# Layer norm in two halves, gate and up products before the router logits, and low-rank folds spread over the expert loop

**Profiler page.** How to read it: one execution, slowest core, us unless ns; L and a number is a source line. 1 busy time by engine, 2 the same in 40 slices (tenths; PEclk the granted TensorE clock), 3 DMA queues, 4 the chain that set the end, 5 groups by cost and what they waited for, 6 DMA issues and landing times. The chain is left out here.

```text
span 2586.5 us, 45678 instructions
## 1 busy us (share of the span) xinstructions
PE 2394.8 (93%) x16428; PEld 1923.7 (74%) x16428; DVE 1670.0 (65%) x3254; ACT 1270.9 (49%) x2618; POOL 498.5 (19%) x623
## 2 busy tenths in 40 slices
PE   6999999999999889999999998799997888899799
PEld 5988889888898776666666665588886667666587
DVE  6666665666666676656666565676675447677667
ACT  3554544545444436556655565343435223577543
POOL 3022010220111023212222110122212212321021
PEclk9999999999999899999999999899998878999899
DMA  2000000000000111001000000111101010011011
GB/s 64 17 4 16 20 4 16 4 16 20 4 0 1 39 33 33 22 24 28 20 20 22 17 17 1 38 48 49 43 31 25 15 44 15 21 25 36 21 44 42
DMA packets 37872, 61.96 MB, mean 24 GB/s; under 512 B 9280, under 2 KB 19600, under 8 KB 36560
## 3 DMA queue, kind: packets, MB, share of 16 engines
q1 hardware_dynamic: 37728, 60.03, 8.1%
HBM read 45.99 MB, written 1.05 MB: 18 GB/s over the span
## 5 line engine op out<-in xcount | busy, mean ns | idle before, releaser
L377 DVE TENSOR_REDUCE negmax<-PS 128x1 f32<-128x1024 f32 x128 | 156.8, 1225 | 193.0 <-PE PS L273 193.0
L357 ACT ACTIVATE PTH<-PS 128x512 fp32r<-128x512 f32 x256 | 139.2, 596 | 250.7 <-PE PS L290 250.7
L163 PE MATMUL PS<-XTH,WH 128*128 128x512 f32 x624 | 254.1, 407 | 7.9 <-POOL DL L902 4.0
L163 PE MATMUL PS<-XTL,WH 128*128 128x512 f32 x624 | 248.8, 399 | 0.0
L163 PE MATMUL PS<-XTH,WL 128*128 128x512 f32 x624 | 248.8, 399 | 0.0
L1981 DVE COPY PT<-PS 128x512 f32<-128x512 f32 (+3 forms) x176 | 93.9, 534 | 217.7 <-PE PS L2061 216.7
L1039 DVE SCALAR_TENSOR_TENSOR X<-PS,G,X 128x256 f32<-128x256 f32 x448 | 185.2, 476 | 3.6 <-PE PS L163 3.6
L934 ACT ACTIVATE HH<-HF 128x512 fp32r<-128x512 f32 x124 | 78.4, 632 | 196.0 <-DVE HF L1023 182.0
L389 DVE TENSOR_TENSOR PTL<-PS,PTH 128x512 fp32r<-128x512 f32 x256 | 163.9, 682 | 11.9 <-ACT PTH L357 11.9
L2061 PE MATMUL PS<-ident,probs 128*128 128x128 f32 x1152 | 158.7, 274 | 1.8 <-ACT PT L1873 1.8
L304 PE MATMUL PS<-PTH,VH 128*128 128x256 f32 x512 | 150.9, 295 | 1.9 <-DVE X L420 1.9
(11 more groups left out here) (319 smaller groups left out, 6871.8 us busy)
## 6 DMA issues: line engine op xcount, KB each, us to landing
raw<-f_wgu SPq DMA_DIRECT2D x54, 256.0 KB, 2.6
raw<-a_w SPq DMA_DIRECT2D x8, 1024.0 KB, 4.8
rawd<-f_wd SPq DMA_DIRECT2D x54, 128.0 KB, 2.5
rawo<-a_wo SPq DMA_DIRECT2D x16, 256.0 KB, 2.6
CH<-QH SPq DMA_DIRECT2D x32, 128.0 KB, 2.3
CL<-QL SPq DMA_DIRECT2D x32, 128.0 KB, 2.3
raw<-a_w SPq DMA_DIRECT2D x8, 384.0 KB, 3.0
WE<-f_w SPq DMA_DIRECT2D x1, 3072.0 KB, 12.9
```

Of the source, the lines that this page charges most:

```text
L163: mm = nc.tensor.matmul(out, a[la], b[rb], start=start and n == 0, stop=stop and n == len(parts) - 1)
L357: nc.scalar.activation(p.pt(p.units[n], j, nb), c.PS[:, T_BANK + m % 2, 0:nb * P] .rearrange("p (b q) -> p b q", q=P), ACT.Copy).then_inc( ...
L377: nc.vector.tensor_reduce(c.negmax[:, n % RING:n % RING + 1], unit_scores(c, p, n), AX.X, ALU.max, negate=True).then_inc(s.max, 1)
```

**Timings so far.**

- time, median of 3 runs: 2590.24 us (2590.11 to 2594.38)
- the profiled execution: 2588.67 us, its span 2586.5 us
- TensorE (PE) busy: 2394.8 us, 93%
- VectorE (DVE) busy: 1670.0 us, 65%
- ScalarE (ACT) busy: 1270.9 us, 49%
- GpSimd (POOL) busy: 498.5 us, 19%
- mean granted TensorE clock: 0.968

**Reference program.**

```python
x = x + _L0_attn_ref(_layernorm(x), ...)   # 16 heads of 128 + 64 rotary, dense
x = x + _L0_ffn_ref(_layernorm(x), ...)    # f0: quantised weights, silu(gate) * up, 6 chunks of 128
x = x + _L1_attn_ref(_layernorm(x), ...)   # a1: 32 query heads, 8 key heads, causal
x = x + _L1_ffn_ref(_layernorm(x), ...)    # f1: 32 experts + 2 shared, softmax router, top 6
x = x + _L2_attn_ref(_layernorm(x), ...)   # a2: linear attention with decay
x = x + _L2_ffn_ref(_layernorm(x), ...)    # f2: 8 experts, softmax router, top 2, low-rank parts
x = x + _L3_attn_ref(_layernorm(x), ...)   # a3: 16 heads of 16, causal
x = x + _L3_ffn_ref(_layernorm(x), ...)    # f3: 8 experts + 2 shared, sigmoid router, top 2

def _L2_ffn_ref(x, gate_weight, gate_lora_A, gate_lora_B, gate_up_proj, down_proj, ...):
    gate_delta = SCALING * (gate_lora_B @ gate_lora_A)
    router_logits = xf @ gate_weight.T + xf @ gate_delta.T
    probs = jax.nn.softmax(router_logits, axis=-1)
    routing_weights, selected = jax.lax.top_k(probs, TOP_K)
    routing_weights = routing_weights / routing_weights.sum(-1, keepdims=True)
    gup = jnp.einsum('th,eho->teo', xf, gate_up_proj)
    gup = gup + SCALING * jnp.einsum('ter,eor->teo', jnp.einsum('th,erh->ter', xf, gup_lora_A), gup_lora_B)
    gates, h = jnp.split(gup, 2, axis=-1)
    h = jax.nn.silu(gates) * h
    out = jnp.einsum('tei,eih->teh', h, down_proj)
    out = out + SCALING * jnp.einsum('ter,ehr->teh', jnp.einsum('tei,eri->ter', h, down_lora_A), down_lora_B)
```

**Patch.**

- Layer norm goes by halves of four tiles; the second half's statistics are taken before the first half is normalised. Consumers wait for two low parts before they work on the first 512 tokens, for four before the rest. Outside f2, the second half's transposes go to PSUM banks 4 and 5.
- In f1 and f3 `gate_up(0)` stands ahead of the logits, with its `product` ahead of the router's chain. Only the second `down` waits for the gates in f1; in f3 the spreading of the gates, ahead of the first `down`, still waits for them.
- In f2 only experts 0 and 1 are folded before the logits. Expert n/2+2 is folded in `down(n)` for even n, into banks 6 and 7, and VectorE adds it to `WE` after `add(n)`; `down(n+1)` waits for that. `WE` comes in four transfers with a semaphore each. The two gate-and-up products of a fold read rows 0 to 15 and 32 to 47 of `LO` and write two banks.

```diff
 def ln_vector(dve, nc, c, s):
 
-    for t in range(NT):
-        nc.vector.bn_stats(c.stats[:, t, :], c.X[:, t, :]).then_inc(s.stats, 1)
-    for t in range(NT):
-        dve.wait_ge(s.stats, t + 1)
-        nc.vector.bn_aggr(c.mv[:, t, :], c.stats[:, t, :]).then_inc(s.aggr, 1)
-    dve.wait_ge(s.aggr, NT)
-    nc.vector.tensor_scalar(c.var[:, :], c.mv[:, :, 1], LN_EPS, None, ALU.add).then_inc(s.var, 1)
-    dve.wait_ge(s.std, 1)
-    nc.vector.reciprocal(c.rstd[:, :], c.std[:, :]).then_inc(s.rstd, 1)
-    dve.wait_ge(s.rstd, 1)
-    for t in range(NT):
-        nc.vector.tensor_scalar(c.XN[:, t, :], c.X[:, t, :], c.mv[:, t, 0:1], c.rstd[:, t:t + 1],
-                                ALU.subtract, ALU.mult).then_inc(s.xn, 1)
+    def stats(h):
+        for t in range(4 * h, 4 * h + 4):
+            nc.vector.bn_stats(c.stats[:, t, :], c.X[:, t, :]).then_inc(s.stats, 1)
+
+    def variance(h):
+        for t in range(4 * h, 4 * h + 4):
+            dve.wait_ge(s.stats, t + 1)
+            nc.vector.bn_aggr(c.mv[:, t, :], c.stats[:, t, :]).then_inc(s.aggr, 1)
+        dve.wait_ge(s.aggr, 4 * h + 4)
+        nc.vector.tensor_scalar(c.var[:, 4 * h:4 * h + 4], c.mv[:, 4 * h:4 * h + 4, 1], LN_EPS, None,
+                                ALU.add).then_inc(s.var, 1)
...
+    def factor(h):
+        dve.wait_ge(s.std, h + 1)
+        nc.vector.reciprocal(c.rstd[:, 4 * h:4 * h + 4], c.std[:, 4 * h:4 * h + 4]).then_inc(s.rstd, 1)
+        dve.wait_ge(s.rstd, h + 1)
+
+    def normalise(h):
+        for t in range(4 * h, 4 * h + 4):
+            nc.vector.tensor_scalar(c.XN[:, t, :], c.X[:, t, :], c.mv[:, t, 0:1], c.rstd[:, t:t + 1],
+                                    ALU.subtract, ALU.mult).then_inc(s.xn, 1)
+
+    stats(0)
+    variance(0)
+    stats(1)
+    factor(0)
+    normalise(0)
+    variance(1)
+    factor(1)
+    normalise(1)
...
 def ln_scalar(act, nc, c, s):
     act.wait_ge(s.var, 1)
-    nc.scalar.activation(c.std[:, :], c.var[:, :], ACT.Sqrt).then_inc(s.std, 1)
-
-
-def xt_tensor(pe, nc, c, s):
+    nc.scalar.activation(c.std[:, 0:4], c.var[:, 0:4], ACT.Sqrt).then_inc(s.std, 1)
+    act.wait_ge(s.var, 2)
+    nc.scalar.activation(c.std[:, 4:8], c.var[:, 4:8], ACT.Sqrt).then_inc(s.std, 1)
+
+
+def xt_bank(b, far):
+
+    return b + 2 if far and b >= 2 else b
+
+
+def xt_tensor(pe, nc, c, s, far=True):
 
     for q in range(2):
         pe.wait_ge(s.xn, 4 * (q + 1))
         for k in range(KT):
             for j in range(4):
-                mm = nc.tensor.transpose(c.PS[:, 2 * q + k, j * P:(j + 1) * P],
+                mm = nc.tensor.transpose(c.PS[:, xt_bank(2 * q + k, far), j * P:(j + 1) * P],
                                          c.XN[:, 4 * q + j, k * P:(k + 1) * P], c.ident[:, :])
             mm.then_inc(s.xt, 1)
 
...
@@ -699,11 +723,10 @@
                 pe.wait_ge(q.loaded, 16 * (1 + len(q.consts)))
                 pe.wait_ge(q.masked, 2)
             xt_tensor(pe, nc, c, s)
-            pe.wait_ge(s.xth, 4)
-            pe.wait_ge(s.xtl, 4)
             def project(i, part):
 
                 pe.wait_ge(s.wl, WPARTS * (i + 1))
+                pe.wait_ge(s.xtl, 2 * (part + 1))
                 for t in range(4 * part, 4 * part + 4):
...
     def src(b, e):
@@ -869,6 +893,11 @@
             give_credit(sp, [s.h])
             for dst, a in small:
                 sp.dma_start(dst, a).then_inc(s.small, 16)
+            if folded:
+                for sem, e, n in ((s.we0, 0, 1), (s.we1, 1, 1), (s.we2, 2, 3), (s.we3, 5, 3)):
+                    sp.dma_start(WE[:, e:e + n, :], f.wgu[:, e:e + n, :]).then_inc(sem, 16)
+                for sem in (s.we0, s.we1, s.we2, s.we3):
+                    sp.wait_ge(sem, 16)
...
@@ -915,7 +944,7 @@
             def split_high(b, e, done):
 
                 if folded:
-                    act.wait_ge(s.foldw, 2 * C)
+                    act.wait_ge(s.foldw, 2 * (e + 1))
...
             ln_scalar(act, nc, c, s)
             if not folded:
                 split_high(0, 0, (None, 1))
-            xt_scalar(act, nc, c, s)
+            xt_scalar(act, nc, c, s, far=not folded)
+            if f.router and not folded:
+                unit(0, 0, 0)
             if f.router:
                 for h in range(2):
                     act.wait_ge(s.lf, h + 1)
@@ -944,7 +975,8 @@
                 f.router_scalar(act, nc, c, s, RW=RW, RWH=RWH, EX=EX, SC=SC, PR=PR, E=E, n_small=n_small)
             for b in range(0 if folded else 1, 2):
                 split_high(b, b, (None, 1))
-            unit(0, 0, 0)
+            if folded or not f.router:
+                unit(0, 0, 0)
...
-        def fold_vector(dve):
-
-            dve.wait_ge(s.small, 16 * n_small)
-            for e in range(C):
-                dve.wait_ge(s.fold, e + 1)
-                b = 4 + 2 * (e % 2)
-                for r, (lo, n) in enumerate(((0, GU), (GU, D))):
-                    nc.vector.scalar_tensor_tensor(out=WE[:, e, lo:lo + n], in0=c.PS[:, b + r, 0:n], scalar=LORA_SCALE,
-                                                   in1=WE[:, e, lo:lo + n], op0=ALU.mult, op1=ALU.add).then_inc(s.foldw, 1)
+        def fold_vector(dve, e):
+
+            dve.wait_ge((s.we0, s.we1, s.we2, s.we2, s.we2, s.we3, s.we3, s.we3)[e], 16)
+            dve.wait_ge(s.fold, e + 1)
+            b = 4 if e == 0 else 6
+            nc.vector.scalar_tensor_tensor(out=WE[:, e, 0:GU].rearrange("p (k n) -> p k n", k=KT), in0=c.PS[:, b:b + 2, 0:D],
+                                           scalar=LORA_SCALE, in1=WE[:, e, 0:GU].rearrange("p (k n) -> p k n", k=KT),
+                                           op0=ALU.mult, op1=ALU.add).then_inc(s.foldw, 1)
+            nc.vector.scalar_tensor_tensor(out=WE[:, e, GU:GU + D], in0=c.PS[:, b, D:2 * D], scalar=LORA_SCALE,
+                                           in1=WE[:, e, GU:GU + D], op0=ALU.mult, op1=ALU.add).then_inc(s.foldw, 1)
...
             if f.add_input:
 
+                dve.wait_ge(s.xn, NT)
                 nc.vector.tensor_tensor(c.X[:, :, :], c.X[:, :, :], c.XN[:, :, :], ALU.add).then_inc(s.xres, 1)
                 dve.wait_ge(s.xres, 1)
...
+            if folded:
+                for e in range(2):
+                    fold_vector(dve, e)
+            if f.router:
+                f.router_vector(dve, nc, c, s, RW=RW, RWH=RWH, RWL=RWL, EX=EX, SC=SC, PR=PR, RP=RP, LM=LM, LS=LS, LR=LR, GS=GS,
+                                TOP=TOP, G=G, GP=GP if f.mixed else None, BIAS=BIAS, E=E, K=K, C=C, n_small=n_small,
+                                first=(lambda: None) if folded else (lambda: product(0, 0, 0)))
...
             if f.quant:
                 dequant(1, 1, 1)
-            product(0, 0, 0)
+            if folded or not f.router:
+                product(0, 0, 0)
 
             def step(i, more):
                 for k in range(4):
                     if more or k < 3:
                         product(4 * i + k + 1, k + 1, 2 * i + (k + 1) // 2)
                     add(4 * i + k, k, 2 * i + k // 2)
+                    if folded and k % 2 == 0 and more:
+                        fold_vector(dve, 2 * i + k // 2 + 2)
...
         @block.tensor
         def _(pe):
-            xt_tensor(pe, nc, c, s)
+            xt_tensor(pe, nc, c, s, far=not folded)
+            def fold(e):
+
+                b = 4 if e == 0 else 6
+                for k in range(KT):
+                    rows = slice(k * PAD, k * PAD + F2_R)
+                    nc.tensor.matmul(c.PS[:, b + k, 0:D], LO[rows, e, 0:P], LO[rows, e, P:P + D], start=True, stop=True)
+                nc.tensor.matmul(c.PS[:, b, D:2 * D], LO[0:F2_R, e, P + D:2 * P + D], LO[0:F2_R, e, 2 * P + D:3 * D],
+                                 start=True, stop=True).then_inc(s.fold, 1)
+
             if folded:
                 pe.wait_ge(s.small, 16 * n_small)
-                for e in range(C):
-                    if e >= 2:
-                        pe.wait_ge(s.foldw, 2 * (e - 1))
-                    b = 4 + 2 * (e % 2)
-                    for k in range(KT):
-                        nc.tensor.matmul(c.PS[:, b, k * D:(k + 1) * D], LO[:, e, k * P:(k + 1) * P], LO[:, e, D:2 * D],
-                                         start=True, stop=True)
-                    nc.tensor.matmul(c.PS[:, b + 1, 0:D], LO[:, e, 2 * D:2 * D + P], LO[:, e, 2 * D + P:3 * D + P],
-                                     start=True, stop=True).then_inc(s.fold, 1)
-
-                pe.wait_ge(s.foldw, 2 * (C - 1))
+                for e in range(2):
+                    fold(e)
+                pe.wait_ge(s.foldw, 2)
                 for k in range(KT):
                     mm = nc.tensor.matmul(c.PS[:, 4, k * E:(k + 1) * E], GL[:, k * P:(k + 1) * P], GL[:, D:D + E],
                                           start=True, stop=True)
                 mm.then_inc(s.lora, 1)
-            pe.wait_ge(s.xth, 4)
-            pe.wait_ge(s.xtl, 4)
-            if f.router:
+
+            def logits():
+                pe.wait_ge(s.xtl, 4)
```

(65 more changed lines are left out.)

**Forecast.** TensorE, busy 93% of the span, was taken to bound the kernel, so gains could come only at the eight block heads. 4.4 + 1.3 + 7 - 0.5 + 11.5 = 23.7 us gave 2566.5 us, between 2559 and 2577.

**After the run.** Faster: a run takes 1.1% less time than it did.

| | before | after |
|---|---|---|
| time, median | 2590.18 us (2588.41 to 2594.38) | 2561.67 us (2560.22 to 2562.15) |
| ratio | | 0.9885, 95% interval 0.9874 to 0.9897 |
| span of the profiled execution | 2586.5 us | 2559.8 us |
| TensorE busy | 2394.8 us | 2385.0 us |
| mean granted TensorE clock | 0.968 | 0.973 |

The kernel is 28.5 us faster, 1.1%. The length of each block, from the first statistics of its layer norm to those of the next one (f3: to the end of the span), shows where. The expected column is the prediction's.

The account below looks back on a forecast made before the run.

Parts of the forecast that it names:

- The expected column: Predicted block differences: a0 to a3 -1.1 us each, f0 -1.3, f1 -7, f2 -11.5, f3 +0.5.
- The price of a fold: f2: a fold in the loop costs 1.28 us at full clock, taken as 1.4 with a short wait for VectorE.
- the shares of the layer norm: Layer norm by halves: 1.1 us gained in each of the four attentions and 1.3 in f0.
- 20 and 8.5: f2: gate and up start about 20 us sooner, six folds in the loop give 8.5 us back; net 11.5.
- TensorE waits for the small operands only: f2's head: with this and two folds ahead instead of eight, gate and up start about 20 us sooner.
- six folds of 2.56 us at the lower clock are paid at 1.4 us each in the loop: f2's loop: at clock 1.00 a fold costs 1.28 us plus a short wait, together 8.5 us given back.
- the forecast's reading, that the place is the gain: f2: two folds ahead and six in the full-clock loop, with only small operands waited for, net 11.5 us.
- 7 was the forecast: f1: with the first unit's products ahead of the router, down(1) comes about 7 us sooner.
- a loss of 0.5 us: f3: down(0) still waits for the gates and the logits stand behind one cold gate and up: 0.5 us lost.
- The step that every attention is held by its transposes: Attention heads: first consumer needs two low parts, then the second transposes are the limit; 1.1 us gained in each.
- The strongest case against: f2's loop: 16-row products pull the clock to 0.50, losing some 50 us, about 2617 us; slower given chance 0.03.

**Why the prediction was right, and which of its terms were not.**

The forecast was 2566.5 us, between 2559 and 2577, and faster; measured were 2561.7 us against 2590.2, ratio 0.9885 (0.9874 to 0.9897). The direction and the order of the gains were right. The price of a fold was mis-sized, and the shares of the layer norm were not where the forecast had them.

**Main cause: the head of f2 (13.5 of the 26.7 us between the profiled spans).** TensorE is the limit of the block: in its loop it waits for nothing. Before, it waited at the head 5.2 us for 3 MB of weights and then folded eight experts for 20.5 us at a granted clock of 0.50. Now the first fold starts 9.0 us after the block's start instead of 14.3, the two folds that are left ahead take 2.7 us, and gate and up start 22.45 us sooner; the loop with six folds in it is 8.93 us longer. The forecast had 20 and 8.5, from two steps: TensorE waits for the small operands only, and six folds of 2.56 us at the lower clock are paid at 1.4 us each in the loop. Both steps held. What the sum left out is the new form of a fold, and that its 8.5 us came so near is luck: it took 1.28 us for a fold and 0.1 of waiting, and the runs show 1.05 us, no waiting, and 0.34 us by which the products beside each fold are slower. Each part of the change was taken back:

- The place. With all eight folds ahead of the logits again, and all else kept, f2 was 2.5 us longer (105.56 to 108.03 us), with the loop at the same pace 3.2, and the kernel took 2565.6 us.
- The row groups. The two gate-and-up products of a fold stand in different groups of rows and run partly at once. With the folds ahead, one fold took 1.71 us so and 2.56 us in one group, both at clock 0.50; f2 grew by another 7.35 us, 0.7 of them by a slower pace of its loop, and the kernel to 2574.2 us. The Trainium skill, "TensorEngine Tiling (Array Packing)", section "Key Properties", says that different tiles can load weights and multiply in parallel; the 0.85 us saved on each fold agree.
- The transfers. WE comes in four, and TensorE itself waits for none of them. With one transfer that it waits for, the first fold started 16.2 instead of 9.0 us after the block's start, f2 was 7.6 us longer and the kernel took 2569.5 us. The forecast had this shorter wait inside its 20 us.

Which part is worth most depends on the order in which they are taken back. One after another, the place brought 2.5 us, the row groups 7.35, and what is left up to the kernel before, the transfers above all, 3.7. But the row groups are worth that much only where eight folds run at the lower clock. An estimate: at full clock they save half of 0.85 us, some 3.4 us for eight folds, and then, of the 9.8 us that place and row groups brought together, the place has the other 6.4. No run had the folds in the loop in one group of rows, so the forecast's reading, that the place is the gain, is neither shown nor refuted for the old form of a fold; for the new form it is 2.5 us.

**Products ahead of the logits: in f1 as forecast.** In the kernel before, TensorE waited for the router's weights:

```profile
1638.03 0.60 PE L163 MATMUL PS<-XTH,RWH 128*32 128x512 f32 x1 [4.20 <-DVE RWL L1172]
```

This wait of 4.20 us shrank to 0.88 us. The 2.37 us for the first HL are gone, and 0.81 us for the second are new. The second down product of f1, the first that needs the gates now, came 6.97 us sooner, and 7 was the forecast. With the logits first again that product came 7.6 us later and the kernel took 2570.4 us. In f3, where the spreading of the gates still waits for them, a loss of 0.5 us had been forecast. The block was 0.54 us longer, but with the logits first again it was no shorter (148.8 us against 148.5), and with f3 unchanged it took 147.0 to 150.9 us in these kernels: 0.5 us are not shown there.

**Layer norm by halves: the total near the forecast, by luck.** Alone, the halves and half waits brought the kernel to 0.9977 of its time (0.9968 to 0.9987), some 6 us; the forecast was 5.7 us, spread as 1.1 us for each attention and 1.3 for f0. But in its profiled execution 2.5 us lay in f1, whose loop ran at a faster pace, and 4.5 us in the five blocks of the forecast. In the changed kernel these blocks gave 3.57 (a0), 0.44 (f0), 0.17 (a1), -0.70 (a2) and 4.13 us (a3). The kernel before, in a0:

```profile
14.23 6.75 DVE L124 TENSOR_SCALAR XN<-X,mv,rstd 128x256 f32<-128x256 f32 x8
14.98 4.87 POOL L567 TENSOR_TENSOR WL<-raw,WH 128x1024 fp32r<-128x1024 f32 x2 [14.54 <-ACT WH L603]
```

The step that every attention is held by its transposes, and gains the same by the half waits, failed in four ways:

- In a0 and a3 the old layer norm was slowed beside GpSimd. Normalising eight tiles took 6.75 and 5.79 us there, and 2.67 us in f2, where GpSimd was idle; single instructions took up to 3.5 us instead of 0.41. By halves, four tiles take 1.38 us before GpSimd starts its split of the weights. The first product came 2.86 and 2.73 us sooner; with the layer norm whole again and the half waits kept it came 1.05 and 0.94 us later, and the kernel took 2566.7 us. The rest, about 1.8 us, is what the half waits bring in a1 too. The Trainium skill, "SBUF — State Buffer", section "Who interferes with whom", says that a VectorE operation in a mode with two ports and a GpSimd operation exclude each other for a whole instruction; the trace agrees in that the lengthened instructions lie beside GpSimd's, but no run here took GpSimd's work away.
- In a1 and a2 the first product came 1.8 and 1.6 us sooner, and a1 gained 0.2 and a2 lost 0.7 us. VectorE ends its fourth low part no sooner than before (in a2 12.1 us after the block's start, before 11.9), and the work of those blocks then queues behind VectorE.
- In f0 the first gate-and-up product waits 3.60 us for GpSimd's low part of the weights, so it came only 0.28 us sooner.
- In a3 not all of the 4.13 us is the halves'. Where the stretch at the lower clock at the block's head was as long as before, kernels with the halves gained 1.3, 1.4 and 3.0 us; the rest came with a shorter stretch, as follows.

**The clock.** TensorE's records show two levels, 1.2 and 2.4 GHz. It stood at the lower one for 168 us of the execution before and for 138 us after. In f2 the lower stretches sum to 41 us before and 20 after. At a3's head the lower stretch lasted 14 us before and 7 after. VectorE's work there is 2.4 us ahead with its low parts and 4.2 us ahead at its first rotary products. In three kernels with the halves in which that stretch stayed at 14 us, a3 took 253.5 to 255.1 us (the halves alone, and the two with all folds ahead); in three in which it was 7 us, 252.2 to 252.4 us (the changed kernel, logits first, one transfer for WE). a3's own instructions are the same in all six. What shortens the stretch stays open. The strongest case against, that the 16-row products pull the clock down in the loop, did not occur: the loop ran at 1.00, with full-size products on both sides of each fold, while eight folds in a row ran at 0.50 wherever they stood ahead.

Open stays why a round of four units takes 16.96 us in some loops and 16.78 in others, without a wait in either; both occur within one execution, and over f1 it makes 3 us. Differences of that size between two medians here were therefore read with the block lengths, and are not shown by the medians alone.

**What to carry to other kernels.**

A change that moves several things at once has to be priced part by part, the small edits too, and each part taken back on its own: what the new place of the folds, their row groups and the split of a 3 MB transfer are worth depends on which of the others are there. An earlier first product is only worth what the engine that has the next wait lets through, so look at when the last input part is ready on VectorE as well. Work that needs no gates belongs ahead of a router's chain, where nothing in front of its consumer waits for the gates anyway. One such place is left in f2: TensorE waits 4.11 us ahead of its first gate and up, 4.01 before, for weights that ScalarE and GpSimd split. ScalarE starts on them at 2074.20, behind the router's exponential, though VectorE had folded the first expert by 2065.12.

**What the hardware showed beyond what was expected.**

- Two float32 products of 16 rows and 256 columns in different row groups shorten a fold of three from 2.56 to 1.71 us at clock 0.50; at clock 1.00 such a fold takes 1.05 us in the loop, and the full-size products between two folds take another 0.34 us more than in a loop without folds.
- A normalising instruction of 0.41 us on VectorE was recorded with up to 3.5 us while GpSimd worked on operands of 128x1024.
- The same loop, at a granted clock of 1.00 and without waits, ran at two paces 1% apart, in different kernels and in different blocks of one execution.
